# Two TensorE steps of the self-attention stage, and the PSUM banks they share, moved by a slot

## What was changed

The shared key is made in slot 5 instead of slot 6, and the gate logits in slot 7 instead of slot 8. ScalarE's and GpSimd's splitting of the shared key into halves stays in slot 7. So the order of the steps, and with it the bank that each waits for, becomes:

| step | waits before for the bank of | waits after for the bank of |
|---|---|---|
| krope | heads3 (made in slot 5) | srow (slot 4) |
| task (3, 3), slot 6 | srow | task (3, 2) |
| nT, slot 6 | task (3, 2) | heads3 |
| task (0, 0), slot 7 | task (3, 3) | krope |
| proj, slot 7 | nT | task (3, 3) |
| rank, slot 7 | krope | nT |
| gate | proj | task (0, 0) |
| task (0, 1), slot 8 | task (0, 0) | proj |
| selT, slot 8 | rank | rank |
| task (0, 2), slot 9 | task (0, 1) | gate |

```diff
-        HALVED_IN = {5: (0, 2), 7: (2, 4), 8: (4, 5), 9: (5, 7), 10: (7, 8), 11: (8, 10)}
+        HALVED_IN = {4: (0, 2), 7: (2, 4), 8: (4, 5), 9: (5, 7), 10: (7, 8), 11: (8, 10)}
...
-            5: [(-1, "heads3")], 6: [(1, "nT"), (1, "krope")], 7: [(-1, "proj"), (1, "rank")],
-            8: [(1, "gate"), (1, "selT")], 9: [(0, "heads0")], 11: [(1, "value2")], 12: [(1, "value0")],
+            5: [(-1, "heads3"), (1, "krope")], 6: [(1, "nT")], 7: [(-1, "proj"), (1, "rank"), (1, "gate")],
+            8: [(1, "selT")], 9: [(0, "heads0")], 11: [(1, "value2")], 12: [(1, "value0")],
...
+        def product_made(r, step):
+
+            if step == "krope":
+                return 1 if r == 0 else 0
+            if step == (3, 3):
+                return 13 if r == B - 1 else 14
+            return nth_product(step) + 1
...
             elif step == "krope":
-                s_mul.wait_ge(eng, r, 1)
+                s_mul.wait_ge(eng, r, product_made(r, step))
...
-            for off, step in [(1 if n >= NEXT_ROW_TASKS else 0, TASK[n])] + PE_STEPS.get(n, []):
-                if h == 0:
-                    off -= 1
-                if (step == "krope" or isinstance(step, tuple) and step[1] != 1) and {-1: prev, 0: cur, 1: nxt}[off]:
-                    yield off, step
+            off = (1 if n >= NEXT_ROW_TASKS else 0) - (1 if h == 0 else 0)
+            if TASK[n][1] != 1 and {-1: prev, 0: cur, 1: nxt}[off]:
+                yield off, TASK[n]
+            if h == 7 and nxt:
+                yield 1, "krope"
```

More of the change, by code:

```diff
@@ L352, in bank_read @@
                 if n in (0, 2, 3):
-                    s_mul.wait_ge(eng, r, nth_product(step) + 1)
+                    s_mul.wait_ge(eng, r, product_made(r, step))
                 if n in (1, 3):
@@ L787, in nope_copies @@
                 if n == 3:
-                    s_mul.wait_ge(act, r, nth_product((g, n)) + 1)
+                    s_mul.wait_ge(act, r, product_made(r, (g, n)))
                     copy(st[:, gg, 0, 0, QC:QC + T], halves[:, 0, :], s_copy, scale=DK ** -0.5 / WSCALE)
@@ L802, in rope_upper @@
             def rope_upper(r, step):
-                k = nth_product(step)
-                s_rot.wait_ge(act, r, k + 1)
+                s_rot.wait_ge(act, r, product_made(r, step))
                 if step == "krope":
@@ L924, in rope_sum @@
             def rope_sum(r, step):
-                k = nth_product(step)
-                s_mul.wait_ge(pool, r, k + 1)
+                s_mul.wait_ge(pool, r, product_made(r, step))
                 first, second = rope_products(r, step)
```

## The program it belongs to

```python
x = x + attn(layernorm(x))        # per row of the batch
# inside attn, 16 heads:
nq, ckv = rms(x @ w_cq), rms(x @ w_ckv)           # "latents"
gate = softmax((x @ w_gate).mean(axis=1))         # 3 numbers for a row: "gate"
k_rope = rope((x @ w_krope) / 16)                 # one for all heads: the shared key, "krope"
idx = top_k(x @ w_imp, 64)                        # "srow", "rank", "selT"
a1 = attention(q, [k_nope, k_rope], v1, causal)
a2 = attention(q, ks(x[idx]), vs(x[idx]))
a3 = attention(q, kw(x), vw(x), causal)
out = (gate[0] * a1 + gate[1] * a2 + gate[2] * a3) @ w_proj     # "proj"
```

## The kernel as it stood

| | |
|---|---|
| time, median of 3 | 1848.37 us (1846.73 to 1856.21) |
| profiled execution | 1857.65 us, its span 1855.9 us |
| TensorE matmuls busy | 1497.6 us, 81% |
| VectorE busy | 1469.0 us, 79% |
| ScalarE busy | 1372.7 us, 74% |
| GpSimd busy | 1114.6 us, 60% |
| between 670 and 690 us (slots 4 to 7 of one row) | TensorE 15.47, VectorE 17.78, ScalarE 15.86, GpSimd 16.35 us busy of 20; TensorE clock granted 0.91 |
| between 710 and 730 us | TensorE 19.64, VectorE 17.20, ScalarE 19.68, GpSimd 15.46 us busy of 20; clock 1.00 |

### One profiled run, no edit

One profiled execution on the slowest core, in us unless ns is written; L12 is line 12 of the kernel. 1 busy time (PEld: TensorE's weight loads), 2 busy tenths in 40 slices (PEclk: granted clock), 3 DMA queues, 4 the chain that ended last, 5 costly groups with the idle time before them and its releaser, 6 DMA issues. The chain is left out here.

```text
span 1855.9 us, 48145 instructions
## 1 busy us (share of the span) xinstructions
PE 1497.6 (81%) x18350; PEld 1170.0 (63%) x18350; DVE 1469.0 (79%) x3487; ACT 1372.7 (74%) x3220; POOL 1114.6 (60%) x887
## 2 busy tenths in 40 slices
PE   3788988988989889889889898855989976975049
PEld 2566666766666666667666666634878865864048
DVE  4798888888888888888888888735898864689876
ACT  2687978879879789888897797844778753586443
POOL 1577777777778787777777787734666640033410
PEclk7899999999999999999999998976988987998569
DMA  4399989999999999999999998964777863355523
GB/s 178 79 189 172 193 174 189 187 170 192 189 173 192 182 175 193 178 189 187 176 188 174 180 191 155 197 141 130 142 153 151 167 136 102 113 194 206 188 90 125
DMA packets 633205, 309.94 MB, mean 167 GB/s; under 512 B 572304, under 2 KB 585616, under 8 KB 632592
## 3 DMA queue, kind: packets, MB, share of 16 engines
q1 hardware_dynamic: 632976, 306.87, 79.9%
HBM read 50.69 MB, written 33.55 MB: 45 GB/s over the span
## 5 line engine op out<-in xcount | busy, mean ns | idle before, releaser
L945 POOL TENSOR_TENSOR PH<-Pr,PH 128x896 f16<-128x896 f32 x256 | 482.7, 1886 | 66.9 <-ACT PH L761 66.6
L877 ACT ACTIVATE Pr<-ps,nmax 128x256 f32<-128x256 f32 (+2 forms) x1536 | 450.8, 398 | 82.0 <-DVE nmax L1160 81.1
L689 PE MATMUL ps<-QK 96*128 96x512 f16 (+2 forms) x2304 | 383.4, 299 | 17.8 <-DMA QK<-st 10.9
L929 POOL TENSOR_TENSOR rot<-rot 128x512 f32<-128x512 f32 x144 | 183.2, 1272 | 189.3 <-DVE rot L1062 189.3
L761 ACT ACTIVATE PH<-Pr 128x896 f16<-128x896 f32 x256 | 243.3, 950 | 16.0 <-ACT Pr L877 0.4
L689 PEld LDWEIGHTS ps<-QK 96*128 96x128 f16 x2304 | 172.4, 100 | 113.6 <-ACT Pr L877 12.8
L1156 DVE TENSOR_REDUCE nmax<-ps 128x2 f32<-128x512 f32 x256 | 174.8, 683 | 37.5 <-PE ps L689 37.1
L722 PE MATMUL ps<-V_upper,PT 128*128 128x33 f16 x2048 | 168.7, 178 | 9.8 <-DMA PT<-PH 9.8
L722 PEld LDWEIGHTS ps<-V_upper,PT 128*128 128x128 f16 x2048 | 161.5, 97 | 16.8 <-issue 11.2
L725 PE MATMUL ps<-V_upper,PT 128*128 128x33 f16 x2048 | 168.4, 178 | 0.0
L723 PE MATMUL ps<-V_lower,PT 128*128 128x32 f16 x2048 | 168.3, 177 | 0.0
(11 more groups left out here) (320 smaller groups left out, 4927.1 us busy)
## 6 DMA issues: line engine op xcount, KB each, us to landing
QK<-st SPq DMA_DIRECT2D x256, 312.0 KB, 5.4
u_scratch<-ubuf SPq DMA_DIRECT2D x16, 768.0 KB, 3.8
ubuf<-u_scratch SPq DMA_DIRECT2D x16, 768.0 KB, 5.7
PT<-PH SPq DMA_TRANSPOSE x288, 4.8
xin<-in_x SPq DMA_DIRECT2D x16, 256.0 KB, 3.3
x_residual<-in_x SPq DMA_DIRECT2D x16, 256.0 KB, 4.0
x_scratch<-x_residual SPq DMA_DIRECT2D x16, 256.0 KB, 2.6
x<-x_scratch SPq DMA_DIRECT2D x16, 256.0 KB, 3.0
```

The lines of the kernel that those rows point to most:

```text
L689: return pe.matmul(out, left, right, start=start, stop=stop, skip_group_check=True)
L877: m = act.activation(out, src, ACT.Exp, bias=nmax[:, h % 2, c:c + 1])
L929: pool.tensor_tensor(first, first, second, ALU.add).then_inc(s_rot.sem, 1)
L945: pool.tensor_tensor(both[:, 1, :], Pr[:, h % 2, :], both[:, 0, :], ALU.subtract)\
```

## Timing with the edit

New time over old: 1.0054, so slower.

The changed kernel took 1861.15 us (median of 12, 1856.20 to 1867.41), the kernel before 1852.56 us beside it (median of 12, 1846.73 to 1859.55): 1.0054 times the time, 95% interval 1.0036 to 1.0072. It is slower, by about 9 us.

The account below looks back on a forecast made before the run. The prediction took TensorE to set the pace in this stage, with no work removed. Fifteen rows, each 2.4 us shorter by the lead at scores 8, give 36 us less: 1812 us, range 1792 to 1838.

Parts of the forecast that it names:

- TensorE's wait of 3.7 us a row ahead of task (0, 0): Slot 7: TensorE waits for task (3, 3)'s bank, read late by VectorE, 48.3 us in 13 rows; the change removes it.
- The waits forecast in its place: Slots 5 to 8: new TensorE waits for the scores row's bank, (3, 3)'s bank, a rope buffer and the residual sum.
- the shared key for the scores row's bank: Slot 5: the shared key waits until the scores row's bank is read, about 677.1, some 1.5 us.
- the projection for the bank of (3, 3): Slot 7: the projection waits for that bank until about 686, starting near 686 instead of 689.18.
- the rope buffer from GpSimd: Slot 7: products of (0, 0) still wait for this buffer, placed at 688.0 instead of 687.03.
- 2.4 us of lead forecast at scores 8: Slot 8: TensorE starts these scores near 692.3 instead of 694.86, counted as 2.4 us a row.
- about 3 forecast at scores 9: Slot 9: TensorE's lead over the old row grows to about 3 us, which would make 45 us in all.
- TensorE has no waits of note between there and the next row's start, so the lead should be kept: From scores 9 to the next row: nothing delays TensorE, so its lead of 2.4 to 3 us lasts.
- the sum of 15 rows times 2.4 us: Whole kernel: fifteen rows have the pattern, each gaining 2.4 us, 36 us in all.
- The strongest way to the other side: Banks of shared key, (3, 2), projection wait as long as before; GpSimd's buffer costs 15 us: 1863 us. Slower: 0.04.

## Afterwards

### Why the prediction was wrong, and where it was right

The forecast was 1812 us, faster by 36 us, in 1792 to 1838 us. Measured were 1861.15 us against 1852.56 us, slower by 0.54%. The table has where TensorE starts the scores of a head, in us from its latents' matmuls in slot 3, as the mean of twelve rows of each trace:

| | scores 6 | 7 | 8 | 9 | 10 | 11 | 12 | 13 | end of row |
|---|---|---|---|---|---|---|---|---|---|
| before | 10.83 | 20.01 | 27.60 | 32.15 | 35.98 | 38.66 | 42.88 | 46.20 | 73.21 |
| the change | 13.73 | 16.63 | 25.16 | 28.22 | 33.26 | 35.94 | 42.71 | 47.01 | 73.78 |
| the change, gate's exponential later on ScalarE | 13.68 | 16.58 | 25.17 | 28.27 | 31.92 | 34.60 | 40.17 | 43.50 | 70.36 |

Right: TensorE's wait of 3.7 us a row ahead of task (0, 0), the next row's first keys and queries, was read as one for the bank of task (3, 3), and it went when that task got another bank (with the gate alone moved it stayed, 45.9 us in 13 rows). The waits forecast in its place came at their sizes: the shared key for the scores row's bank (about 1.5 us forecast, 0.8 to 1.6 measured), the projection for the bank of (3, 3) (1.37 us, its start where forecast, within half a microsecond), the rope buffer from GpSimd a microsecond later in its row than before (at 688.3 on the old row's times, 688.0 forecast). Their balance was right as well: 2.4 us of lead forecast at scores 8 and 2.44 measured, about 3 forecast at scores 9 and 3.93 measured.

Wrong: the step "TensorE has no waits of note between there and the next row's start, so the lead should be kept", on which the sum of 15 rows times 2.4 us stood. By scores 12 the lead is 0.17 us, at scores 13 it is 0.81 us behind. The forecast read the old trace's lack of waits there as slack, and followed the moved steps through TensorE, VectorE and GpSimd, but not through ScalarE's order, nor to the copies that hang on it. There was some slack at scores 12, but no more than the lead. Before, the key copy of group 3 (the keys and queries of heads 12 to 15) was issued 30.1 us into the row and had landed at 39.0, 3.9 us ahead of the scores that need it. After the change it was issued at 32.7 and landed at 42.7, just as these scores start. These are means of twelve rows.

The main cause of the slower time is the place of the gate's exponential in ScalarE's order. With the gate step in slot 7 it stands ahead of the exponentials of head 7 instead of behind them. It waits 4.0 us a row for VectorE (51.9 us in 13 rows), as VectorE makes its operand behind the residual sum and the columns that pick the selected tokens, and all ScalarE work behind it waits too. It waited before the change as well (40.0 us in 13 rows), but behind the exponentials of head 7, where it couldn't hold up the key copy of group 3. The change with this one instruction put back behind the exponentials of head 7, and nothing else, took 1813.75 us: 47 us less than the change, and 2.0% less than the kernel before. That is within 2 us of the forecast, in part by luck: the lead was 3.88 us at scores 9, but is cut to 2.71 us by scores 12, by a wait for the key copy (issued at 30.5, landed at 40.1) that the forecast didn't have, and it is 2.85 us at the row's end, where 2.4 us were counted. Between the change and this kernel a row differs by 3.42 us, lost in three places of the table: 1.39 us between scores 9 and 10 (heads0, the transposing of the first four heads' outputs, waits 1.17 us for the bank of task (0, 1), whose upper half ScalarE copies late), 1.20 us between scores 11 and 12 (the key copy of group 3 is issued at 32.7 instead of 30.5 us into the row, being in one queue behind the transposing copy of head 7), and 0.97 us between scores 12 and 13, where TensorE's clock is down after that wait. Elsewhere it gets 0.14 us back.

Each part by itself: the shared key in slot 5 alone took 1842.85 us (8 us faster than before), the gate in slot 7 alone 1866.03 us (15 us slower). With the shared key already moved, the gate's step in slot 7 on TensorE and VectorE gains 29 us (1842.85 to 1813.75 us). One more step then stands between task (0, 1) and the next user of its bank, and the wait there, 24.0 us in 13 rows, is gone; ScalarE's wait of 25.2 us for the gate's operand goes with it, and what each is worth wasn't measured. The same move on ScalarE loses 47 us. The change as made is the sum of the three: 8 and 29 us gained, 47 us lost. Issuing the key copy of group 3 ahead of the transposing copy of head 7, with all else as changed, gave 1839.34 us, so about half of the loss comes back when that queue no longer holds the copy up.

The strongest way to the other side was named as bank waits and the later rope buffer becoming as long as the wait removed. The end was on that side, but not by that way: those waits kept to their forecast sizes.

Full DMA engines are not the bound at this speed: their share was 0.95 to 1.02 in every 73 us both before and after, and yet the same transfers fitted into rows of 70.36 us, with a share of 1.00 to 1.07, in the fastest kernel (the change with the gate's exponential put back). What is open is why the key copy of group 3 takes longer from its first issue to its landing, 8.8 us before, 10.0 after the change and 9.6 in the fastest kernel, and with it how much of the 35.4 us of waits for key copies that remain there comes from the load on the DMA engines and how much from the queue's order.

### What to carry to other kernels

When a step moves to an earlier slot, follow it on every engine that takes part in it, the smallest instruction too: an instruction that waits holds back all behind it in its engine's order, and it should stand behind the urgent work that is ready first, whatever slot the others have it in. A stretch without waits on the bounding engine doesn't say how much slack there is: the key copy landed 3.9 us early here, and the lead was to be 3 to 4 us. So when TensorE is to come 3 us earlier, ask of each copy when it lands, when it is issued and what stands ahead of it in its queue. Parts of a change may be moved on one engine and left on another, and that was worth 47 us here.

### What the runs showed of the hardware that was not expected

The two `pick` instructions of VectorE, which build the columns that pick the selected tokens, took 1.83 us together in 14 of the 16 rows after the change. Before, they took between 0.48 and 3.11 us, 1.66 us in the mean of the 16 rows. What GpSimd does at that moment tells these apart. After, in the row shown above, GpSimd and the second of the two:

```profile
689.88 1.89 POOL L951 TENSOR_TENSOR PH<-Pr,PH 128x896 f16<-128x896 f32 x1
691.72 0.43 POOL L940 TENSOR_TENSOR st<-junk,st 128x128 f16<-128x128 f32 x1
```

```profile
691.77 0.46 DVE L1052 SCALAR_TENSOR_TENSOR pick<-iota,rank,chosen 128x64 f32<-128x64 f32 x1
```

The first `pick` is issued at 690.40, inside an instruction of GpSimd that ends at 691.76, and is done at 691.84. The second is issued at 691.77, inside the next one of GpSimd, which ends at 692.15, and is done at 692.23. Each ends 0.08 us behind the instruction of GpSimd that it met, and so it is in 31 of the 32 meetings in this execution. In the same row before, they ran from 693.08 in 0.48 us, while GpSimd was idle from 693.07 to 693.50. A row earlier, before the change, they were issued at 619.48 and 620.64, inside two instructions of GpSimd that end at 620.63 and 622.48, and were done at 620.72 and 622.56. The Trainium skill, SBUF — State Buffer, section "Who interferes with whom", says that a VectorE instruction with two inputs in SBUF and a GpSimd instruction that reads SBUF can't run together, and that the one issued first keeps the other out to its end. The trace agrees, by these ends. In the row after the change the pair took 1.35 us more than alone, and the gate's wait was longer by that, by estimate from these rows. It isn't the main cause: in the fastest kernel `pick` took 1.83 us as well, and with the gate alone moved it took 0.88 us in the mean of twelve rows, and that kernel was the slowest.

A short wait of TensorE may or may not cost a second time, through its clock. After 2.11 us of idling at head 12, in the kernel as changed, the granted clock was 0.64 from 708 to 711 us, and the scores took 1.30 us for three matmuls; after 1.36 us of idling at the same place in the fastest kernel they took 0.82 us.
